# An expert layer and a linear attention in one kernel: second product in fp32, gates through DRAM, other pacing

**Profile.** One profiled execution on the slowest core, in us unless ns is written; L12 is line 12 of the kernel. 1 busy time (PEld: TensorE's weight loads), 2 busy tenths in 40 slices (PEclk: granted clock), 3 DMA queues, 4 the chain that ended last, 5 costly groups with the idle time before them and its releaser, 6 DMA issues.

```text
span 697.5 us, 7463 instructions
## 1 busy us (share of the span) xinstructions
PE 590.9 (85%) x2436; PEld 404.3 (58%) x2436; DVE 491.4 (70%) x862; ACT 405.6 (58%) x660; POOL 204.1 (29%) x217
## 2 busy tenths in 40 slices
PE   3899999878999777795577899977877956899997
PEld 3788877765555433454365655544444525688885
DVE  4888777776645998865558465489898355876665
ACT  3599998667566222345247656633224704799995
POOL 0022112012531676640001144056655100122212
PEclk9999999989999998899778899999799978999999
DMA  5223000000000000000000000000000000000000
GB/s 183 62 89 121 1 0 1 1 0 1 1 0 1 0 1 0 2 0 0 1 0 1 0 1 0 1 16 0 1 0 2 0 1 0 15 1 1 15 1 16
DMA packets 2487, 9.41 MB, mean 13 GB/s; under 512 B 272, under 2 KB 272, under 8 KB 2192
## 3 DMA queue, kind: packets, MB, share of 16 engines
q1 hardware_dynamic: 2448, 8.93, 3.8%
HBM read 7.88 MB, written 1.05 MB: 13 GB/s over the span
## 4 chain that ended last, share of the span: by engine, by line
PE 54%; DVE 22%; issue 15%; ACT 5%; POOL 3%; DMA 1%; POOLq 0%; ACTq 0%; DVEq 0%; SPq 0%
PE U L189 7%; PE U L191 6%; PE U L190 6%; PE Y L207 6%; PE Y L206 6%; PE Y L208 6%; DVE pool_a L686 4%; PE U L217 3%; DVE hlo L665 3%; ACT hhi L477 2%; DVE xnt L609 2%; DVE R L678 2%; PE R L276 2%; POOL xT L833 1%; PE OB L253 1%
## 5 line engine op out<-in xcount | busy, mean ns | idle before, releaser
L665 DVE TENSOR_TENSOR hlo<-h,hhi 128x512 fp32r<-128x512 f32 x256 | 202.2, 801 | 157.3 <-ACT hhi L477 156.8
L476 ACT ACTIVATE h<-U,small 128x512 f32<-128x512 f32 x256 | 178.2, 696 | 204.5 <-PE U L191 190.5
L833 POOL TENSOR_TENSOR xT<-xT,gy 128x512 f32<-128x512 f32 x64 | 87.0, 1359 | 414.6 <-DVE gy L672 414.6
L477 ACT ACTIVATE hhi<-U,small 128x512 fp32r<-128x512 f32 x256 | 176.9, 691 | 0.0
L189 PE MATMUL U<-xhi,wlo 128*128 128x512 f32 x256 | 123.4, 482 | 3.1 <-DVE wlo L591 1.7
L191 PE MATMUL U<-xhi,whi 128*128 128x512 f32 x256 | 105.4, 412 | 0.0
L190 PE MATMUL U<-xlo,whi 128*128 128x512 f32 x256 | 105.2, 411 | 0.0
L206 PE MATMUL Y<-hhi,wlo 128*128 128x512 f32 x256 | 104.4, 408 | 0.0
L207 PE MATMUL Y<-hlo,whi 128*128 128x512 f32 x256 | 103.8, 405 | 0.0
L208 PE MATMUL Y<-hhi,whi 128*128 128x512 f32 x256 | 102.9, 402 | 0.0
L844 POOL TENSOR_TENSOR qs<-q,pool_a 128x512 f32<-128x512 f32 x64 | 80.7, 1261 | 26.6 <-DVE pool_a L686 26.6
(11 more groups left out here) (130 smaller groups left out, 642.8 us busy)
## 6 DMA issues: line engine op xcount, KB each, us to landing
pool_a<-wexp_dram SPq DMA_DIRECT2D x8, 512.0 KB, 3.7
small<-small_dram SPq DMA_DIRECT2D x1, 1134.0 KB, 9.6
xT<-xT_dram SPq DMA_DIRECT2D x2, 512.0 KB, 5.6
pool_a<-const_dram SPq DMA_DIRECT2D x1, 1024.0 KB, 5.8
out_dram<-xT SPq DMA_DIRECT2D x4, 256.0 KB, 2.0
const<-const_dram SPq DMA_DIRECT2D x1, 416.0 KB, 5.6
```

Source lines behind the costliest of these rows:

```text
L476: act.activation(h32[:, n % H32, :], src, ACT.Relu, bias=bias)
L477: act.activation(hhi[:, n % HS, :], src, ACT.Relu, bias=bias).then_inc(h_f, 1)
L665: dve.tensor_tensor(hlo[:, n % HS, :], h32[:, n % H32, :], hhi[:, n % HS, :], ALU.subtract).then_inc(h_lo, 1)
L833: pool.tensor_tensor(dst, dst, gy[:, g % 2, :], ALU.add).then_inc(acc, 1)
```

**Old kernel.**

| | before |
|---|---|
| time, median of 3 runs | 703.28 us (701.75 to 703.43) |
| profiled execution, its own time | 699.3 us |
| its span | 697.5 us |
| TensorE matmul busy | 590.9 us (85%) |
| VectorE busy | 491.4 us (70%) |
| ScalarE busy | 405.6 us (58%) |
| GpSimd busy | 204.1 us (29%) |
| one multiply by k, one scan on VectorE | 0.683 us, 1.221 to 1.280 us |
| one combination on VectorE | 0.745 us |
| gate transposes, busy | 39.6 us for 256 |
| mean granted TensorE clock | 0.936 |
| DMA | 9.41 MB, 13 GB/s over the span |

**Reference program.**

```python
x = x + 0.5 * ffn(_layernorm(x))
x = x + attn(_layernorm(x))
x = x + 0.5 * ffn(_layernorm(x))

# ffn: E, K, C, F = 8, 2, 128, 512; all 8 experts for every token
probs = softmax(x_flat @ router_w.T)
top_w, top_idx = top_k(probs, 2)
top_w = top_w / (sum(top_w) + 1e-9)
h = relu(einsum('tc,efc->tef', x_flat, w1) + b1)
y = einsum('tef,ecf->tec', h, w2) + b2
out = sum of the 2 chosen y, weighted by top_w

# attn: 4 heads, K = 16, V = 32; r, w, k, v, g from token-shifted mixes of x
S = exp(-exp(w_t)) * S + k_t v_t          # a scan over 1024 tokens
o_t = q_t . (S_before + u * k_t v_t)
o = groupnorm(o) * gn_weight + gn_bias
out = (o * silu(g)) @ W_o.T
```

**Modification.**

- The second expert product is one fp32 matmul from one fp32 hidden tile, where there were three fp32r ones; w2 is used as loaded.
- The gates of a stage are transposed once, written to DRAM and read back broadcast to all partitions into a buffer of 16 tiles, where every expert's gate was transposed by TensorE and copied by ScalarE.
- Weights have buffers of their own and load without waits on the splits; the DMAs ahead of the first expert are smaller and in another order, and the first routing runs beside the first experts.
- The second product trails the first by 2 quarter tiles (4 before) and no longer carries over into the next stage's first tile except from stage 0 to 1.
- The attention's steps start and follow one another sooner, and the scan takes one value channel per quarter tile, in 32 slots where there were 16. Its group norm is split: the bias part goes through four matmuls of its own (`out_offset`), started ahead of the scaled part.
- Routing handles both batches in one set of operations.

```diff
-T_AN, T_Z, T_MUS, T_PR, T_SC, T_PO = 6, 13, 17, 27, 35, 55
-H32, HS, QS, SS = 4, 6, 8, 4
-
+LAG = 2
+EQ = 2
+NQ = E // EQ
+HS, QS, SS = 5, 8, 4
+
+T_Z, T_MUS, T_PR, T_SC = 8, 9, 14, 20
+T_PO = T_SC + NV + 2
+T_LN1 = 40
...
+def combine_slot(g):
+
+    i = g % TILES
+    return 4 * g + 6 + (3 if i == 0 else 0)
...
+            def weights(e):
+                sp.dma_start(w1raw[:, e, :], wi[:, e, 0]).then_inc(w1_in[e], 16)
+                sp.dma_start(w2[:, e].rearrange("p f n -> p (f n)"), wi[:, e, 1]).then_inc(w2_in[e], 16)
+
+            def gates_write(s):
+                sp.wait_ge(g_row, s + 1)
+                sp.dma_start(gate_dram[s], gate_rows[:, :]).then_inc(g_out[s], 16)
+                sp.wait_ge(g_out[s], 16)
+
+            def gates_read(s, b):
+                if s > 0:
+                    sp.wait_ge(comb, (s - 1) * TILES + (b + 1) * E)
+                rows = gate_dram[s].rearrange("(b k e t) p -> b k (e t p)", b=NB, k=NQ, e=EQ)
+                for k in range(NQ):
+                    sp.dma_start(G[:, b, k * EQ:(k + 1) * EQ, :].rearrange("p e n -> p (e n)"),
+                                 rows[b, k].partition_broadcast(P)).then_inc(g_in[b][k], 16)
...
+            weights(0)
+            sp.dma_start(const[:, C_ID + P:C_SEL], const_in[:, C_ID + P:C_SEL]).then_inc(const_l, 16)
+            for e in range(1, 4):
+                weights(e)
+            gates_write(0)
+            gates_read(0, 0)
+            for e in range(4, E):
+                weights(e)
+            gates_read(0, 1)
+            sp.dma_start(xT[:, 1, :, :], xi[:, 1]).then_inc(xh1_in, 16)
+            sp.dma_start(w(0, W_RT), small_in[:, 0:W_RT]).then_inc(small_l, 16)
             sp.dma_start(sel_raw, const_in[:, C_SEL:C_ALL]).then_inc(sel_l, 16)
...
-                dst = U[item % 3][:, :]
-                mm(dst, wlo[:, e, 0, f, :], xhi[:, b, :], start=True, stop=False)
-                mm(dst, whi[:, e, 0, f, :], xlo[:, b, :], start=False, stop=False)
-                mm(dst, whi[:, e, 0, f, :], xhi[:, b, :], start=False, stop=True).then_inc(up, 1)
-
-            def wait_u(item):
-                g, f = divmod(item, 5)
-                if f < FC:
-                    pe.wait_ge(h_f, g * FC + f + 1)
-                else:
-                    pe.wait_ge(g_c, g + 1)
-
-            def ffn_down(g, f):
-                e, n = g % E, g * FC + f
...
+            def ffn_down(n):
+                g, f = n // FC, n % FC
+                if g < E and f == 0:
+                    pe.wait_ge(w2_in[g], 16)
                 if f == 0 and g >= 2:
                     pe.wait_ge(comb, g - 1)
-                pe.wait_ge(h_lo, n + 1)
-                dst = Y[g % 2][:, :]
-                mm(dst, wlo[:, e, 1, f, :], hhi[:, n % HS, :], start=(f == 0), stop=False)
-                mm(dst, whi[:, e, 1, f, :], hlo[:, n % HS, :], start=False, stop=False)
-                mm(dst, whi[:, e, 1, f, :], hhi[:, n % HS, :], start=False, stop=(f == FC - 1)).then_inc(down, 1)
-
-            def gates_out(s, i):
-
-                b, e = divmod(i, E)
-                item = 5 * (s * STEPS + i) + FC
-                wait_u(item - 3)
-                pe.wait_ge(gates, 2 * s + b + 1)
-                for t in range(4):
-                    last = pe.transpose(U[item % 3][:, t * P:(t + 1) * P], gate[:, 4 * b + t, e:e + 1].to_broadcast([P, P]), ident)
-                last.then_inc(g_T, 1)
+                pe.wait_ge(h_f, n + 1)
+                mm(Y[g % 2][:, :], w2[:, g % E, f, :], hid[:, n % HS, :], start=(f == 0), stop=(f == FC - 1)).then_inc(down, 1)
...
+            def gates_turn(s):
+                pe.wait_ge(gates, s + 1)
+                pe.transpose(A(s, 2)[0:64, P:2 * P], gate[:, :, :, :].rearrange("p b e t -> p (b e t)"), ident).then_inc(g_T, 1)
...
-                if T_SC <= t < T_SC + NV // 2:
-                    v_spread(h, 2 * (t - T_SC))
-                    v_spread(h, 2 * (t - T_SC) + 1)
-                if T_SC + 3 <= t < T_SC + 3 + NV // 2 and (t - T_SC - 3) % 2 == 0:
-                    reduce(h, (t - T_SC - 3) // 2)
+                    proj_vbh(s, 1, W_G, 4, 1)
+                if T_SC <= t < T_SC + NV:
+                    v_spread(s, h, t - T_SC)
+                if T_SC + 5 <= t < T_SC + 5 + NV and (t - T_SC - 5) % 4 == 0:
+                    reduce(s, h, (t - T_SC - 5) // 4)
...
+            def out_offset(s, h):
+                pe.wait_ge(yoff_r, NG * (h + 1))
+                pe.wait_ge(sd_r, h + 1)
+                pe.wait_ge(ysc_r, NG * (h + 1))
+                for b in range(NB):
+                    for g in range(NG):
+                        mm(A(s, b)[:, :], w(W_O + (g * NB + b) * P, P), y_off[:, g, :], start=(g == 0), stop=False)
...
             for s, (half, h) in enumerate(STAGES):
-                for i in range(STEPS):
-                    g = s * STEPS + i
-                    for f in range(FC):
-                        ffn_up(s, i, f)
-                        if g > 0:
-                            ffn_down(g - 1, f)
-                        beside(s, h, 4 * i + f)
-                    gates_out(s, i)
+                for t in range(SLOTS):
+                    n = s * SLOTS + t
+                    ffn_up(n)
+                    if t >= LAG or s == 1:
+                        ffn_down(n - LAG)
+                    beside(s, h, t)
+                if s > 0:
+                    for n in range(LAG):
+                        ffn_down((s + 1) * SLOTS - LAG + n)
                 if h is not None:
+                    out_scaled(s, h)
                     for b in range(NB):
-                        to_channels(LN_FFN[s + 1] + b, 1 - b)
-            for f in range(FC):
-                ffn_down(4 * STEPS - 1, f)
+                        prep_src(s + 1, b)
+                    for b in range(NB):
+                        to_channels(LN_FFN[s + 1] + b, A(s + 1, 1 - b))
...
-            def relu(s, i, f):
-                g = s * STEPS + i
-                n = g * FC + f
+            def relu(n):
                 act.wait_ge(up, n + 1)
-                if n >= H32:
-                    act.wait_ge(h_lo, n - H32 + 1)
                 if n >= HS:
                     act.wait_ge(down, n - HS + 1)
-                bias = w(W_B1 + i % E * FC + f, 1)
-                src = U[(5 * g + f) % 3][:, :]
-                act.activation(h32[:, n % H32, :], src, ACT.Relu, bias=bias)
-                act.activation(hhi[:, n % HS, :], src, ACT.Relu, bias=bias).then_inc(h_f, 1)
-
-            def gate_copy(s, i):
-                g = s * STEPS + i
-                act.wait_ge(g_T, g + 1)
-                if g >= 2:
-                    act.wait_ge(comb, g - 1)
-                act.activation(G[:, g % 2, :], U[(5 * g + FC) % 3][:, :], ACT.Copy).then_inc(g_c, 1)
+                act.activation(hid[:, n % HS, :], U[n % 3][:, :], ACT.Relu, bias=w(W_B1 + n % (E * FC), 1)).then_inc(h_f, 1)
...
-            def split_h(n):
-                dve.wait_ge(h_f, n + 1)
-                dve.tensor_tensor(hlo[:, n % HS, :], h32[:, n % H32, :], hhi[:, n % HS, :], ALU.subtract).then_inc(h_lo, 1)
...
+            def scale_weights(s, h):
+                for g in range(NG):
+                    dve.wait_ge(sq_r, NG * h + g + 1)
+                    dve.scalar_tensor_tensor(out=y_sc[:, g, :], in0=A(s, 1 + g)[:, :], scalar=w(W_GW + g, 1), in1=sg[:, g, :],
+                                             op0=ALU.mult, op1=ALU.mult).then_inc(ysc_r, 1)
```

More of the change, by code:

```diff
@@ L96, in program @@
         rs = sb("rs", [P, 8, 8])
[L97 to L101, removed]
+        gate = sb("gate", [P, NB, E, 4])
+        gate_rows = sb("gate_rows", [NB * E * 4, P])
+        G = sb("G", [P, NB, E, NT])
+        hid = sb("hid", [P, HS, NT])
         gy = sb("gy", [P, 2, NT])
         xa = sb("xa", [P, NB, NT + 1])
-        qs = sb("qs", [P, QS, NT])
-        delta, xm, z0, z1 = qs[:, 0:2, :], qs[:, 2:4, :], qs[:, 4:6, :], qs[0:64, 6, :]
+        aw = sb("aw", [P, NT])
+        quk = sb("quk", [P, NT])
         q = sb("q", [P, NT])
@@ L132, in program @@
         xn_hi, xn_lo, xa_rdy = sem("xn_hi"), sem("xn_lo"), sem("xa_rdy")
-        lg, lg_sub, p_exp, gates = sem("logits"), sem("logits_sub"), sem("p_exp"), sem("gates")
-        up, h_f, h_lo, down = sem("up"), sem("h_f"), sem("h_lo"), sem("down")
-        g_T, g_c, comb, acc = sem("g_T"), sem("g_c"), sem("comb"), sem("acc")
+        lg, lg_sub, p_exp, gates, g_T, g_row = sem("logits"), sem("logits_sub"), sem("p_exp"), sem("gates"), sem("gates_T"), sem("gate_rows_r")
+        up, h_f, down = sem("up"), sem("h_f"), sem("down")
@@ L150, in _ @@
             xi = xT_in.rearrange("p (h b n) -> p h b n", h=2, b=NB)
[L151 to L159, removed]
+            wi = wexp_in.rearrange("p (e a n) -> p e a n", e=E, a=2)
@@ L164, in _ @@
-            for s in (2, 3):
+            for s in range(1, 4):
+                gates_write(s)
                 for b in range(NB):
-                    sp.wait_ge(acc, s * STEPS + (b + 1) * E)
```

(230 more changed lines are left out.)

436 lines of the change are left out of this document (204 added, 232 removed).

**Forecast.** The prediction took TensorE to set the pace nearly everywhere after the change: 399 us of quarter tiles plus about 160 gives 559, or 570 at clock 0.98; with idle time a span of 627, a time of 632 us, between 606 and 668.

**Outcome.** The kernel now needs 13.2% less time.

The kernel after takes 609.69 us (median of 4 runs, 608.77 to 610.27) against 702.51 us beside it: ratio 0.8683, 95% interval 0.8655 to 0.8711. The profiled execution's span is 607.4 us.

What follows compares the result with a forecast made beforehand.

Steps and rivals of the forecast that it cites:

- TensorE's price of the product: Second expert product: one fp32 matmul takes TensorE 0.86 us, making a quarter tile 1.56 us where it was 1.40 plus about 0.11.
- the feared case of gaps everywhere and 720 us: Single fp32 products or tighter attention handshakes open 0.6 us gaps per quarter tile, clock 0.9, about 720 us; slower: chance 0.03.
- The 0.11 us a quarter tile for the old gate transposes: TensorE's gate transposes in the kernel before, put at about 0.11 us per quarter tile on top of 1.40 us.
- The dense stages grow by 3 us each: Stages without attention: the dearer second product on TensorE lengthens each by some 3 us.
- TensorE setting the pace in the scans: Scan stretch, one scan per quarter tile: TensorE has about 2.5 us of work against VectorE's 2.1, so TensorE sets the pace.
- TensorE's total: Whole kernel: 399 us of quarter tiles plus about 160 for attention, routing and transposes, 559, or 570 at clock 0.98.
- Idle time: TensorE's idle time over the whole kernel: 17 us at the start, 25 between stages, 3 at the end, 12 of stalls.
- The two normalisations between stages: Serial normalisations at the stage transitions, claimed to leave TensorE idle for 25 us.

**Why the forecast held, and which of its terms were off.**

**The main cause.** In the kernel before TensorE waited for VectorE, mostly in the two stages with attention: they took 228 and 232 us, with VectorE busy for 163 and 161 us and TensorE's records showing 42 and 44 us idle. After the change they take 180 and 182 us and TensorE idles for 7 in each; its granted clock there also rose, from 0.92 and 0.90 to 0.98 and 0.96. In the first of the two VectorE's scans ended 18.1 us of the old idle time, its group norm 8.8 and a layer norm 6.6; after the change no wait for a scan or the group norm is left. These two stages gave 98 us and the start 9; the other two stages took 17 back, which leaves the 90 us by which the span fell. Put the other way, as an estimate from the clock records: 74 us less idle time, 19 less lost at half clock, 3 more work. It took two parts together.

The fp32 second product takes a subtraction on VectorE and an eviction on ScalarE out of each quarter tile; alone in the kernel before it took 673.3 us against 700.4, 27 us less, though it gives TensorE some 40 us more work at full clock. No run separates the subtraction from the eviction; with the split product put back in the kernel after, VectorE was busy for 81 of the 87 us of the scan stretch and ScalarE for 39, so there it was mostly the subtraction that held TensorE up. Spreading the scans, one channel to a quarter tile in place of two, lets TensorE have enough work beside each scan; with two channels again the kernel after took 648.6 us, 40 more than its 608. The two depend on each other: with the split product back, the spread scans still left VectorE the limit (81 of 87 us) and the kernel took 656.3 us, 48 more, so the fp32 product is worth more with the scans spread (48) than without (27). Seen from the other side, everything but the fp32 product gave 44 us on the kernel before (700.4 to 656.3), and 65 on top of the fp32 product.

The gates come third: with TensorE and ScalarE making them again the kernel took 627.5 us, 19 more. From the 673.3 us of the fp32 product alone down to 608 are 65 us; scans and gates make up 59 of them, if they are simply added. The other 6 no run divides. In the traces the wait for the group norm, 8.8 us in each stage with attention before and 4.5 with the fp32 product alone, is gone in the kernel after, with one or two scans to a quarter tile, so its split and its earlier place are the likeliest source, which no run tried alone; the start and the first stage together are only 2 us shorter than with the fp32 product alone. The routing of both batches at once was not tried by itself.

**TensorE's price of the product: held.** The forecast took an fp32 product at 0.86 us and a quarter tile at 1.56 us. In the last stage the quarter tiles follow one another every 1.55 us. That fp32 products stand singly between fp32r ones costs nothing more, so the feared case of gaps everywhere and 720 us did not come. That case was also priced too low for its own terms: gaps of 0.6 us in 256 quarter tiles are 154 us and 559 us of work at a clock of 0.9 are 621, which with the 57 us of idle time is over 800. The 0.11 us a quarter tile for the old gate transposes was a little high: four of them pass in 0.35 us, 0.09 a quarter tile.

**"The dense stages grow by 3 us each": half right.** The last stage grew from 112.8 to 116.8 us. The first grew from 101.7 to 115.2, and 12.8 of these 13.5 us are TensorE's busy time: the first logits, 6.8 us of records, now run inside it. Its idle time went only from 3.0 to 3.7 us, nearly all of it in one place, where TensorE was busy for 7.3 of 11 us while the first gates and the fifth expert's weights came in; those weights stand behind 2 MB of gates in the same queue, and the DMA engines were busy for 0.96 of that stretch:

```profile
36.00:47.00 11.00, 7.31 (x24) 3.91 (x23) 2.10 (x3) 3.39 (x6) 1.66 (x2) 1.00 0.96 336
```

The start's 9 us and about half of this stage's 13.5 belong together: the logits moved from the one to the other.

**TensorE setting the pace in the scans: held, with a size off.** Forecast were 2.5 us a quarter tile against VectorE's 2.1; measured 71 us for 31, or 2.29, with TensorE busy for all of it. The reductions were taken at 0.47 us a channel, and take 0.27.

**TensorE's total: held.** Forecast 570 us busy, measured 575.0, with a granted clock of 0.969 for the 0.98 that was assumed. Without the time lost at half clock it is about 557 us, for the 559 of the forecast.

**Idle time: the mis-sized term.** The forecast gave TensorE 57 us of idle time and it had 32.4. The two normalisations between stages were put at 25 us, more than their whole length; but out of 11.2 and 10.6 us from the output projection to the first product, TensorE idles for only 4.0 and 4.3, since it projects, turns x and turns it back in between. The start was put at 17 us, and TensorE is idle for 8.9 of its 13.4. The end was put at 3 and has 4.6 of its last 7.4 idle; stalls were put at 12, and 10.7 are left for them. The kernel after, both transitions and the end:

```profile
297.00:308.20 11.20, 7.24 (x26) 3.82 (x24) 8.03 (x30) 1.19 (x3) 1.27 (x1) 0.83 0.00 0
480.00:490.60 10.60, 6.32 (x25) 3.39 (x24) 8.04 (x30) 1.19 (x3) 1.26 (x1) 0.91 0.01 2
600.00:607.40 7.40, 2.85 (x8) 1.02 (x6) 0.75 (x1) 0.69 (x1) 1.44 (x2) 1.00 0.09 35
```

The balance: 24.6 us less idle, 5.0 more busy, and 2.3 us between span and time where 5 were allowed. That is 24.6 - 5.0 + 2.7 = 22.3 us, the whole way from the 632 us forecast to 609.7. The 13.6 us of TensorE's own work in the two transitions were already in the sum as its work, so they were counted twice. The time came out near the lower end of the 606 to 668 us that were given, and it is this term that put it there.

VectorE's scan is the instruction for which TensorE waited in the scan stretch before, and the dearest of VectorE there: 1.22 us for 512 elements where the product beside it takes 0.69. This goes with the Trainium skill, "DVE: opcode table, instruction layouts, handler registers and perf-mode slots", section "Datapath and trigger behaviour", by which the built-in scan program runs at half throughput; the trace has it at 1.22 / 0.69 = 1.8 times.

**What to carry to other kernels.**

- A helper engine that does a piece of every tile counts by the stretch in which it has other work too. An fp32 product that costs TensorE 0.16 us more a quarter tile was worth 27 to 48 us, because it freed VectorE of 0.8 us there; in a stage of expert work alone it cost 6 to 8.
- Put the work of two engines side by side for each step of the order: two scans to a step were 4.05 us of VectorE against about 3.0 of TensorE, one scan 2.1 against 2.3. Spread the slower engine's work until the bound engine leads in every step.
- Fewer waits of TensorE came with more time at full clock: about 19 of the 90 us. Count idle time, time lost at half clock and work as three terms; with the fp32 product alone they moved by -40, -26.5 and +38.5 us.
- When idle time is forecast, take TensorE's own work out of a serial stretch before its length is called idle.

**What the runs showed of the hardware.**

A short pause of TensorE cost more than its own length. In the kernel after, TensorE was busy for 2.5 of 6 us at the normalisation between the second and the third stage; the clock fell, and stayed low for nearly 14 us of fully busy TensorE that followed (five neighbouring stretches):

```profile
297.00:302.00 5.00, 4.56 (x16) 2.15 (x15) 2.42 (x5) 0.00 (x0) 1.27 (x1) 1.00 0.00 0
302.00:308.00 6.00, 2.48 (x12) 1.67 (x11) 5.50 (x26) 1.19 (x3) 0.00 (x0) 0.70 0.00 0
308.00:315.00 7.00, 6.98 (x28) 6.30 (x27) 1.68 (x6) 1.28 (x2) 0.00 (x0) 0.50 0.00 0
315.00:322.00 7.00, 7.00 (x27) 5.51 (x27) 2.28 (x11) 2.79 (x4) 0.00 (x0) 0.54 0.00 1
322.00:336.00 14.00, 12.11 (x44) 6.89 (x43) 9.74 (x36) 8.52 (x14) 0.00 (x0) 1.00 0.17 56
```

At a granted clock of 0.50, the lower level of 1.2 GHz, TensorE did in the 14 us from 308 to 322 what takes it about 7 at 2.4 GHz, more than the 4 us of idle time that came before (an estimate from the clock of the two rows). After the next normalisation it was the same: a granted clock of 0.50 from 490 to 504 us with TensorE busy throughout. In the kernel before, the same place was back at full clock sooner, 0.57 in the 4 us from 352 and 0.91 in the 19 after them. What made the difference between the two is not shown.

At the very start the distance between products tells more than the row. The stretches there show a granted clock of 1.00 in both kernels, but up to about 28 us the fp32r products start every 0.43 us (19.12 after 18.69 in the kernel after, 25.07 after 24.64 in the one before), as at the lower level.

At the lower level the fp32r products start every 0.42 to 0.43 us (308.82, 309.24 and the next start, 309.67). The Trainium skill, "TensorE: Matmul & The Clock Gate", section "Wait — 56ns, not 53.3ns?", gives 426.7 ns from start to start for 512 columns at 1.2 GHz and 215.7 at 2.4. The trace agrees with the first; at full clock it has 0.233 us, with new weights for every product, and the measured number decides.
